# Once-only GpSimd work behind the even units of an attention loop, and two streams of a sparse stage re-interleaved

## What was changed

GpSimd's once-only works keep their order and their content. Before, one stood behind each of units 0 to 10: the five weight pieces behind 0, 1, 2, 3, 4, the three steps of the fill behind 5, 6, 7, the bias parts behind 8, 9, 10. Now the weight pieces stand behind 0, 2, 4, 6, 8, the fill behind 2, 4, 6 and the bias parts behind 8, 10, 12. The lists START, MERGED and CLOSE hold the same steps in another interleaving of the streams; no step of the arithmetic is changed.

```diff
@@ -551,13 +551,15 @@
 
         for u in range(2 * B - 2):
             unit(u)
-            if u < len(ffn_pieces):
-                ffn_low(u)
-            elif u < len(ffn_pieces) + 3:
-                spread(u - len(ffn_pieces))
-            elif u < len(ffn_pieces) + 6:
+            if u % 2 == 0 and u < 10:
+                ffn_low(u // 2)
+            if u in (2, 4, 6, 8):
+                eng.wait_ge(ffn_lo, u // 2 + 1)
+            if u in (2, 4, 6):
+                spread(u // 2 - 1)
+            if u in (8, 10, 12):
                 eng.wait_ge(v_moved, u // 2 + 1)
-                bias_part(u - len(ffn_pieces) - 3)
+                bias_part((u - 8) // 2)
             if u < 2:
                 bias_rows(u)
         move_values(2 * B - 2)
@@ -1151,38 +1153,38 @@
-START = ["p0.mask", "p1.mask", "p0.T", "p1.T", "p0.wo", "init0", "p1.wo", "p0.x", "f0.ln", "f0.T", "f0.rt",
-         "init1", "f0.lg", "f0.m0c", "f0.mk", "f0.m1c", "p1.x", "wt0", "f0.m0", "f0.m1", "f0.d0", "f1.ln",
-         "f0.m2", "f0.d1", "f0.m3", "f0.d2", "f0.m4", "f1.T", "f0.d3", "f0.m5", "f0.d4", "f1.rt", "f1.lg",
-         "f0.m6", "f1.m0c", "f1.mk", "f0.d5", "f0.m7", "f1.m1c", "f0.d6", "f1.m0", "f0.d7", "f0.end", "f1.m1",
-         "f1.d0", "f1.m2", "f1.d1", "p0.mask", "f1.m3", "p0.T", "f1.d2", "f1.m4", "p0.wo", "p0.x", "f0.ln",
-         "f1.d3", "f1.m5", "f1.d4", "f1.m6", "f0.T", "f1.d5", "f1.m7", "wt1", "f0.rt", "f0.lg", "f0.m0c",
-         "f1.d6", "f1.d7", "f1.end", "f0.mk", "f0.m1c", "p1.mask", "f0.m0", "f0.m1", "p1.T", "f0.d0", "wt2",
-         "f0.m2", "f0.d1", "f0.m3", "f0.d2", "f0.m4", "p1.wo", "p1.x", "f0.d3", "f1.ln", "f0.m5", "f0.d4",
...
+START = ["p0.mask", "p1.mask", "p0.T", "p1.T", "p0.wo", "p1.wo", "init0", "p0.x", "f0.ln", "f0.T", "f0.rt",
+         "f0.lg", "f0.m0c", "f0.mk", "f0.m1c", "p1.x", "init1", "f0.m0", "f0.m1", "wt0", "f1.ln", "f0.d0",
+         "f0.m2", "f0.d1", "f0.m3", "wt1", "f0.d2", "f1.T", "f0.m4", "f0.d3", "f0.m5", "f1.rt", "f0.d4",
+         "f0.m6", "f1.lg", "f0.d5", "f0.m7", "f1.m0c", "f1.mk", "f1.m1c", "f0.d6", "f1.m0", "f0.d7", "f0.end",
+         "p0.mask", "f1.m1", "wt2", "f1.d0", "f1.m2", "p0.T", "f1.d1", "wt3", "f1.m3", "f1.d2", "f1.m4",
+         "p0.wo", "f1.d3", "p0.x", "f0.ln", "wt4", "f1.m5", "f1.d4", "f1.m6", "f0.T", "f1.d5", "f1.m7", "f0.rt",
+         "f1.d6", "f0.lg", "f1.d7", "f1.end", "f0.m0c", "f0.mk", "f0.m1c", "p1.mask", "f0.m0", "p1.T", "f0.m1",
+         "f0.d0", "f0.m2", "f0.d1", "f0.m3", "p1.wo", "p1.x", "f0.d2", "f1.ln", "f0.m4", "f0.d3", "f0.m5",
...
@@ -1195,23 +1197,23 @@
 
 BEFORE = list(counted(START))
 
-MERGED = ["g.T", "rec7", "g.m0", "g.u0", "o.x", "g.m1", "g.u1", "g.d0", "g.m2", "g.u2", "o.mean", "g.d1", "z.y",
-          "o.ln", "g.m3", "g.u3", "g.d2", "g.m4", "g.u4", "o.T", "g.d3", "g.m5", "z.ln", "g.u5", "o.wo", "g.d4",
-          "g.m6", "g.u6", "z.rms", "g.d5", "g.m7", "g.u7", "z.T", "g.d6", "g.d7", "z.o0", "g.end", "z.o1",
-          "f1.ln", "z.o2", "z.o3", "z.o4", "f1.T", "z.o5", "z.o6", "z.o7", "f1.rt", "z.o8", "f1.lg", "og",
+MERGED = ["g.T", "rec7", "g.m0", "g.u0", "o.x", "g.m1", "g.u1", "g.d0", "g.m2", "g.u2", "o.mean", "z.y", "o.ln",
+          "g.d1", "g.m3", "g.u3", "g.d2", "g.m4", "o.T", "g.u4", "g.d3", "z.ln", "g.m5", "g.u5", "g.d4", "o.wo",
+          "g.m6", "g.u6", "z.rms", "g.d5", "g.m7", "g.u7", "g.d6", "z.T", "g.d7", "z.o0", "z.o1", "z.o2",
+          "g.end", "f1.ln", "z.o3", "z.o4", "f1.T", "z.o5", "z.o6", "z.o7", "f1.rt", "z.o8", "f1.lg", "og",
           "f1.m0c", "f1.m1c", "f1.mk", "rec0", "rec1", "f1.m0", "rec2", "f1.m1", "f1.d0", "rec3", "f1.m2",
-          "rec4", "f1.d1", "f1.m3", "f1.d2", "f1.m4", "rec5", "f1.d3", "f1.m5", "rec6", "f1.d4", "f1.m6",
-          "f1.d5", "f1.m7", "o.rms", "f1.d6", "f1.d7", "f1.end"]
-CLOSE = ["g.T", "rec7", "g.m0", "g.u0", "g.m1", "g.u1", "g.d0", "g.m2", "g.u2", "g.d1", "g.m3", "g.u3",
-         "o.mean", "o.ln", "g.d2", "g.m4", "g.u4", "g.d3", "g.m5", "g.u5", "g.d4", "g.m6", "g.u6", "o.T",
-         "g.d5", "z.y", "g.m7", "o.wo", "o.x", "e.rms", "g.u7", "e.gT", "g.d6", "g.d7", "e.x", "g.end", "e.m0",
-         "e.u0", "e.m1", "e.u1", "e.d0", "f1.ln", "e.m2", "e.u2", "e.d1", "f1.T", "e.m3", "e.u3", "f1.rt",
-         "e.d2", "f1.lg", "e.m4", "f1.m0c", "e.u4", "f1.mk", "f1.m1c", "e.d3", "e.m5", "f1.m0", "e.u5", "f1.m1",
-         "e.d4", "e.m6", "e.u6", "f1.d0", "e.d5", "e.m7", "e.u7", "e.d6", "f1.m2", "e.d7", "e.gend", "e.ln",
-         "f1.d1", "f1.m3", "f1.d2", "f1.m4", "e.T", "f1.d3", "f1.m5", "f1.d4", "e.rt", "e.lg", "f1.m6",
-         "f0.m0c", "f0.mk", "f1.d5", "f0.m1c", "f0.m0", "f0.m1", "f1.m7", "f0.d0", "f0.m2", "f0.d1", "f0.m3",
-         "f0.d2", "f0.m4", "f0.d3", "f0.m5", "f0.d4", "f0.m6", "f1.d6", "f0.d5", "f0.m7", "f1.d7", "f0.d6",
-         "f1.end", "f0.d7", "e.end"]
+          "rec4", "f1.d1", "f1.m3", "f1.d2", "rec5", "f1.m4", "rec6", "f1.d3", "o.rms", "f1.m5", "f1.d4",
+          "f1.m6", "f1.d5", "f1.m7", "f1.d6", "f1.d7", "f1.end"]
+CLOSE = ["g.T", "rec7", "g.m0", "g.u0", "g.m1", "g.u1", "o.mean", "o.ln", "g.d0", "g.m2", "g.u2", "g.d1",
+         "g.m3", "g.u3", "g.d2", "g.m4", "g.u4", "g.d3", "g.m5", "g.u5", "g.d4", "g.m6", "g.u6", "o.T", "g.d5",
+         "z.y", "g.m7", "o.wo", "o.x", "e.rms", "g.u7", "g.d6", "e.gT", "e.x", "g.d7", "g.end", "e.m0", "e.u0",
+         "e.m1", "e.u1", "e.d0", "e.m2", "f1.ln", "e.u2", "e.d1", "f1.T", "e.m3", "e.u3", "f1.rt", "e.d2",
+         "e.m4", "e.u4", "e.d3", "e.m5", "e.u5", "f1.lg", "e.d4", "e.m6", "e.u6", "f1.m0c", "e.d5", "e.m7",
+         "f1.mk", "e.u7", "f1.m1c", "f1.m0", "e.d6", "f1.m1", "e.d7", "f1.d0", "e.gend", "e.ln", "f1.m2",
+         "f1.d1", "f1.m3", "e.T", "f1.d2", "f1.m4", "f1.d3", "e.rt", "e.lg", "f1.m5", "f0.m0c", "f1.d4",
+         "f0.mk", "f0.m1c", "f1.m6", "f0.m0", "f1.d5", "f0.m1", "f1.m7", "f0.d0", "f0.m2", "f0.d1", "f0.m3",
+         "f0.d2", "f0.m4", "f0.d3", "f0.m5", "f0.d4", "f0.m6", "f0.d5", "f0.m7", "f1.d6", "f0.d6", "f1.d7",
+         "f0.d7", "f1.end", "e.end"]
 Z_NEXT = Z_START[1:] + steps("z.o", NOUT) + ["og"] + steps("rec", T8)[:CUT]
 Z_HERE = ["z.y"] + steps("rec", T8)[CUT:] + ["o.mean", "o.ln", "o.T", "o.wo", "o.rms"]
 assert sorted(MERGED) == sorted(W_STREAM + Z_NEXT + Z_HERE)
```

## The computation

```python
# 1: attention, 16 heads of 16; only the 60% of queries with the largest
#    max - mean of their scores are kept
scores = jnp.einsum('bhqd,bhkd->bhqk', q, k) * scale
sparsity = scores.max(axis=-1) - scores.mean(axis=-1)
_, top_idx = jax.lax.top_k(sparsity, U)
...
out = jnp.zeros_like(q).at[bi, hi, top_idx].set(out_sel)
return out @ Wo + bo
# 2 and 4: block-sparse FFN, 16 blocks of 64 hidden units, 4 chosen per token
_, idx = jax.lax.top_k(prob, TOPK)
h = jnp.einsum('nd,ibd->nib', xf, w1b) + b1b
h = jax.nn.relu(jnp.where(mask[:, :, None], h, 0))
y = jnp.einsum('nib,dib->nd', h, w2b) + b2
# 3: gated linear attention over the batch axis, then a gated FFN
S = a_t[..., None] * S + k_t[..., :, None] * v_t[..., None, :]
...
ffn = _silu(normed @ w_gate.T) * (normed @ w_up.T) @ w_down.T
```

## Baseline

| what | value |
|---|---|
| median of the runs | 1562.42 us |
| profiled execution, its own time | 1563.17 us |
| its span in the trace, mean granted clock | 1561.4 us, 0.977 |
| TensorE busy | 1473.3 us, 94% |
| VectorE, ScalarE, GpSimd busy | 1111.0, 664.9, 557.6 us |
| chain that ended last | PE 53%, issue 19%, DVE 13%, POOL 8%, ACT 4% |

### Its profile

How to read it: one execution, slowest core, us unless ns; L and a number is a source line. 1 busy time by engine, 2 the same in 40 slices (tenths; PEclk the granted TensorE clock), 3 DMA queues, 4 the chain that set the end, 5 groups by cost and what they waited for, 6 DMA issues and landing times.

```text
span 1561.4 us, 25522 instructions
## 1 busy us (share of the span) xinstructions
PE 1473.3 (94%) x8840; PEld 1049.0 (67%) x8840; DVE 1111.0 (71%) x2127; ACT 664.9 (43%) x971; POOL 557.6 (36%) x705
## 2 busy tenths in 40 slices
PE   8898999999997699999989899999999999999998
PEld 7443344444442388888867687888888788888787
DVE  6887888888888845555665777777776777776543
ACT  1566677777776322222334332433334243332211
POOL 6446446537640114322421433323323332322420
PEclk9999999999998899999999999999999999999999
DMA  4423223223220401100110101001010000100001
GB/s 119 108 56 74 56 60 78 61 60 77 54 62 26 139 1 55 41 28 28 46 31 14 28 1 26 16 1 40 0 40 0 21 19 0 40 0 14 14 1 27
DMA packets 56414, 61.04 MB, mean 39 GB/s; under 512 B 15733, under 2 KB 41637, under 8 KB 56349
## 3 DMA queue, kind: packets, MB, share of 16 engines
q1 hardware_dynamic: 42653, 43.89, 10.6%
q0 software_dynamic: 13408, 16.29, 4.9%
q10 hardware_dynamic: 288, 0.00, 0.0%
HBM read 25.51 MB, written 8.90 MB: 22 GB/s over the span
## 4 chain that ended last, share of the span: by engine, by line
PE 53%; issue 19%; DVE 13%; POOL 8%; ACT 4%; SPq 1%; DMA 1%; POOLq 0%; ACTq 0%; DVEq 0%
PE ps L1961 15%; PE ps L1989 10%; PE ps L958 5%; PE ps L943 4%; PE ps L929 4%; PE ps L886 3%; POOL h L1564 3%; DVE mc L630 2%; PE ps L1972 2%; POOL kT L1537 2%; PE ps L1947 2%; PE ps L896 1%; PE ps L2001 1%; DVE race L729 1%; DVE top L728 1%
## 5 line engine op out<-in xcount | busy, mean ns | idle before, releaser
L630 DVE TENSOR_REDUCE mc<-ps 128x2 f32<-128x1024 f32 x256 | 305.5, 1220 | 46.2 <-PE ps L929 45.7
L1989 PE MATMUL ps<-w_hi,h 128*128 128x256 f32 x1024 | 220.7, 299 | 6.0 <-DVE h L1801 6.0
L1868 ACT ACTIVATE h<-ps 128x512 fp32r<-128x512 f32 x128 | 75.8, 597 | 314.0 <-PE ps L2019 314.0
L1801 DVE SCALAR_TENSOR_TENSOR h<-ps,h 128x512 fp32r<-128x512 f32 x128 | 87.6, 690 | 128.7 <-ACT h L1868 126.0
L346 POOL DMA_DIRECT2D k_st<-k_hi x256 | 124.1, 491 | 152.7 <-PE ps L943 75.3
L1989 PEld LDWEIGHTS ps<-w_hi,h 128*128 128x128 f32 x1024 | 166.9, 190 | 13.7 <-DVE h L1801 11.2
L1961 PE MATMUL ps<-xT_b,w_hi 128*128 128x512 f32 x512 | 166.8, 407 | 0.0
L1564 POOL TENSOR_TENSOR h<-hf,h 128x512 fp32r<-128x512 f32 x56 | 72.5, 1294 | 250.5 <-DVE h L1814 250.5
L1989 PE MATMUL ps<-w_lo,h 128*128 128x256 f32 x512 | 143.9, 281 | 0.0
L943 PE MATMUL ps<-q_st,k_st 64*128 64x512 f32 x512 | 122.7, 478 | 16.6 <-ACT pT1b L816 5.0
L1537 POOL TENSOR_TENSOR kT<-kT,aT 128x128 f32<-128x128 f32 (+6 forms) x56 | 72.0, 1286 | 156.4 <-DVE pr L1728 106.6
(11 more groups left out here) (276 smaller groups left out, 3498.4 us busy)
## 6 DMA issues: line engine op xcount, KB each, us to landing
q_st<-q_hi SPq DMA_DIRECT2D x256, 32.0 KB, 2.1
k_st<-k_hi POOLq DMA_DIRECT2D x256, 32.0 KB, 1.9
q_st<-q_lo SPq DMA_DIRECT2D x128, 32.0 KB, 2.0
k_st<-k_lo POOLq DMA_DIRECT2D x128, 32.0 KB, 1.9
x<-in_x_dram SPq DMA_DIRECT2D x8, 512.0 KB, 3.9
x_dram<-x SPq DMA_DIRECT2D x8, 512.0 KB, 2.9
yn<-x_dram SPq DMA_DIRECT2D x16, 256.0 KB, 3.7
x<-x_dram SPq DMA_DIRECT2D x16, 256.0 KB, 3.7
```

The costliest lines, as they stand in the source:

```text
L630: v.tensor_reduce(mc[par][:, qt, 2 * HU + j:MC:NPAIR], ps[:, at:at + 2, :], AX_X, ALU.max).then_inc(max_done, 1)
L1801: v.scalar_tensor_tensor(lo[:, :], ps[:, RING[s] + m % 2, :], 0.0, hi[:, :].bitcast(F32), ALU.max, ALU.subtract).then_inc(F[s]["hl"], 1)
L1868: a.activation(h[s][m % 2][0][:, :], ps[:, RING[s] + m % 2, :], ACT.Relu).then_inc(F[s]["relu"], 1)
L1989: last = t_.matmul(ps[:, ACC[s] + t // 2, (t % 2) * D:(t % 2 + 1) * D], h[s][m % 2][a][:, t * P:(t + 1) * P], ws[k][:, m, :], start=m == 0 ...
```

## Measured

Run time stayed within half a per cent, down by 0.41%.

The kernel after the change takes 1558.25 us (median of 7 runs, 1555.07 to 1559.04), the kernel before 1563.41 us beside it (7 runs, 1561.67 to 1566.0). The ratio is 0.9959, with a 95% interval of [0.9948, 0.9969]: 0.4% faster, some 5 us instead of the 11 us that were forecast.

What follows compares the result with a forecast made beforehand. TensorE, nearly always busy in attention, was taken to be held up by late operands. Removing two collisions saves 2 x 5.6 = 11.2 us, lists zero, and attention's gain reaches the end: 1551 us, range 1542 to 1559.

Steps and rivals of the forecast that it cites:

- GpSimd's weight pieces behind odd units hold VectorE's xT_lo: Attention, start of even units: pieces behind units 1 and 3 delay xT_lo, 4.31 us against 0.69; TensorE idles 2.93 us.
- A collision costs 5.6 us, two of them 11.2 us: Attention loop: iteration of 62.04 us with a collision, 56.47 without; some 2.9 us is wait, the rest lower clock.
- Fill and bias parts cost nothing where they stood: GpSimd's fill and bias parts in attention: no loss to be seen before the change, none expected after.
- The new lists count as zero: Sparse stage: the lists add no work and TensorE has little idle time, so zero, give or take some 5 us.
- the 5 us either way: Sparse stage: the allowance around the zero effect put on the new lists, give or take some 5 us.
- The way to the other side: Loop bodies: new interleaving adds 1.3 us TensorE wait in about 13, clock falls: 17 us, 1568 us; chance of slower 0.06.

## Afterwards

### Why the prediction was half right

It gave 1551 us in a range of 1542 to 1559 us; 1558.25 us came out, at the slow edge of the range, and the gain of 5 us is under half of the forecast. The change has two halves that work against each other: GpSimd's works behind even units make the kernel 0.67% faster, the new lists make it 0.29% slower. The prediction had the first half right and put the second at zero.

**GpSimd's weight pieces behind odd units hold VectorE's xT_lo: right, and the main cause of the gain.** In the loop of attention an even unit starts with VectorE's subtraction xT_lo = xT - xT_hi. Before, a subtraction of GpSimd on a 128x1024 weight piece from the odd unit ahead ran into it, twice; xT_lo took 4.31 us instead of 0.69 us, and TensorE stood idle for 2.93 us behind it. With nothing but the weight pieces moved, the kernel took 1556.32 us against 1564.74 us of the kernel before beside it, and the top-k started at 475.7 us instead of 485.5 us, as early as with every work moved. With a second piece put directly behind the first one, xT_lo took 6.60 us and TensorE waited 5.22 us.

The trace agrees with the Trainium skill, SBUF — State Buffer, section Who interferes with whom: a VectorE instruction with two inputs in SBUF contends with a GpSimd instruction that reads SBUF, and the ports that they share are an exclusive lock. In the place where the pieces stand now, VectorE's maxima have one input, in PSUM (1.21 to 1.23 us each, as elsewhere), and its value copies read PSUM beside one tile of SBUF (0.42 us).

**A collision costs 5.6 us, two of them 11.2 us: about right.** The two loop iterations that held a collision took 62.62 and 61.72 us before and take 56.93 and 56.48 us now: 5.7 and 5.2 us. Both parts of the price were there: the wait of 2.93 us, and the clock, which was 0.89 in the stretch with the collision and is 1.00 in it now. The start of the top-k came only 9.67 us earlier in the traces. Of the missing 1.5 us, 0.85 us lies ahead of the first collision, where GpSimd still does the same in both kernels; over eight traces that point is reached between 120.54 and 122.75 us, so this is no more than scatter. The Trainium skill, TensorE: Matmul & The Clock Gate, section Part 1: The HAM clock gate, tells of two clocks, 1.2 and 2.4 GHz, that follow how busy the array has been; the fall behind the wait, and its absence without the wait, agree with that.

**Fill and bias parts cost nothing where they stood: right.** With them left behind odd units the top-k started at 475.7 us; with them moved too, at 475.6 us.

**The new lists count as zero: wrong, and this is where the missing gain went.** The prediction argued that they add no work and that TensorE has little idle time in the sparse stage. Both are true, and neither bears on it: an order can make new idle time. With the new lists alone the kernel took 1569.53 us against 1564.74 us, ratio 1.0029 [1.0017, 1.0041]; with the works alone 1555.2 us, ratio 0.9933 [0.9917, 0.995]. The 0.29% are 4.5 us. They lie within the 5 us either way that the prediction allowed the lists; its reasoning had no place for them, and that the result is inside the range is owed to this allowance.

The largest part is the end of the loop body. A hidden tile is split before TensorE multiplies it: ScalarE makes the high part and VectorE the low part. The new list puts a recurrence step and the final rms scaling, 1.5 us of VectorE's time, ahead of one such split that they stood behind before, and TensorE waits 0.70 us for it. With that part of the list put back, the body fell from 92.06 to 91.28 us and the kernel took 1553.26 us, ratio 0.9918 [0.9902, 0.9935] to before; with that part alone made new, the body rose from 91.36 to 92.09 us. The loop runs five times, 3.7 us in all. Which of the steps brought forward makes the split late was not tried one by one; that it is the rms scaling is an estimate from the starts and ends in one body.

**The way to the other side: the right mechanism, with wrong sizes.** It was said that a worse interleaving could make TensorE wait 1.3 us more in each of 13 bodies, with a fall of the clock. It waits 0.73 us more, in five bodies, and the granted clock stays at 1.00 in the loop.

**Still open.** By the times nothing more of the lists' cost is left to explain: with the end of the body put back and all else of the lists new, the ratio to before is 0.9918 [0.9902, 0.9935], with no new list at all 0.9933 [0.9917, 0.995], and the intervals overlap. By the traces 1.6 us of the 5.3 us lost behind attention lie outside the five bodies. 0.26 us of them are in the opening list and not told apart from scatter. The other 1.3 us lie behind the loop, and half of that recurs: from the first router of the closing list to the end it is 79.96 to 80.03 us in five traces with the old closing list and 80.57 to 80.60 us in three with the new one. Which of its steps make this was not tried.

### What to carry to other kernels

Work that an engine does once and off the critical path is free only beside the right neighbour: put GpSimd's two-operand subtractions where VectorE reads PSUM or a single tile, and look for an instruction that is several times its own median. A change of order is never zero by default: for each step that is brought forward, ask which instruction of the same engine it now stands ahead of, and whether the bottleneck waits for that one. When a change has two halves, price each one by itself, and multiply what a loop body loses by the number of times that the loop runs.

### What had not been expected of the hardware

With two weight pieces in a row behind unit 1, VectorE's held subtraction was recorded from 122.96 us on, 1.4 us before GpSimd's was recorded to start at 124.34 us, while GpSimd was still recorded with the issue of a transfer; alone it would have ended at 123.65 us. In this trace the order of the recorded starts does not tell which engine was first. The issue of transfers is not what held it: after the change the same subtraction runs from 123.45 us beside GpSimd's issues (123.06 to 124.83 us) and takes 0.69 us. The Trainium skill, SBUF — State Buffer, section 🔬 SBUF: two separate sides, has it that whichever starts first gets the ports; by the recorded starts that would have been VectorE, and it was VectorE that was held. The same page speaks of one whole instruction for which the other is blocked; here VectorE was held through two of GpSimd's in a row, 4.66 us, and finished 0.56 us behind them.
